# Scattering turned attention weights into DRAM by target, and fetching them with one load

## The diff under test

The scratch had the layout (source partition, target block, half, column), 2 x 128 x 4 x 2 x 256 floats with its two buffers. It becomes (source block, target partition, half, column). Each half is stored by four transfers in place of one; each takes the 32 partitions of one source block and writes its four target blocks to their 32 target rows each, in rows of 1 KB. The load of a phase becomes one transfer of 128 target partitions by four source blocks by 2 KB, in place of four transfers of 256 KB whose outermost dimension is the four target blocks. The counts that the waits use follow.

```diff
             def save_blocks(f, half):
+
                 sp.wait_ge(transposed, 2 * f + half + 1)
-                sp.dma_start(blocks_d[f % 2, :, :, half], blocks_half[:, half]
-                             ).then_inc(saved[half], 16)
+                for a in (0, 2, 1, 3):
+                    rows = slice(BLOCK * a, BLOCK * (a + 1))
+                    sp.dma_start(blocks_d[f % 2, a, :, half].rearrange("(b j) c -> j b c", b=BLOCKS),
+                                 blocks_half[rows, half]).then_inc(saved[half], 16)
 
             def move_blocks(f):
-
                 for half in range(2):
-                    sp.wait_ge(saved[half], 16 * (f + 1))
+                    sp.wait_ge(saved[half], 16 * BLOCKS * (f + 1))
                 if f:
                     sp.wait_ge(values_done, f)
                 else:
                     sp.wait_ge(xt_lo_done, CH)
-                width = GG * TH * NODES // BLOCKS
-                for a in range(BLOCKS):
-                    rows = slice(BLOCK * a, BLOCK * (a + 1))
-                    sp.dma_start(e_t[:, width * a:width * (a + 1)], blocks_d[f % 2, rows].rearrange("j b m c -> b j (m c)")
-                                 ).then_inc(moved, 16)
+                sp.dma_start(e_t[:, :].rearrange("p (a c) -> p a c", a=BLOCKS),
+                             blocks_d[f % 2].rearrange("a p m c -> p a (m c)")).then_inc(moved, 16)
@@ TensorE, values
-                    pe.wait_ge(moved, 16 * BLOCKS * (f + 1))
+                    pe.wait_ge(moved, 16 * (f + 1))
@@ VectorE, turn_blocks
-                    dve.wait_ge(saved[half], 16 * f)
+                    dve.wait_ge(saved[half], 16 * BLOCKS * f)
@@ kernel
-    blocks = nc.dram_tensor("blocks", [2, P, BLOCKS, 2, 2 * TH * BLOCK], F32, kind="Internal").ap()
+    blocks = nc.dram_tensor("blocks", [2, BLOCKS, P, 2, 2 * TH * BLOCK], F32, kind="Internal").ap()
```

## The program it belongs to

```python
q, k, v = (split_heads(x @ W.T) for W in (Wq, Wk, Wv))
a = einsum('bhnd,bhmd->bhnm', q, k) * 512 ** -0.5 + (adj + adj)[:, None]
a = where(any(a != 0, axis=-1, keepdims=True), a, -inf)
p = softmax(a, axis=-1); p = where(isnan(p), 0, p)
o = einsum('bhnm,bhmd->bhnd', p, v)
out = layernorm(x + merge_heads(o) @ Wo.T)      # all float32
```

## The kernel as it stood

| | |
|---|---|
| median of three runs | 2162.87 us (2161.1 to 2163.74) |
| profiled execution, its own time | 2158.4 us |
| its span | 2156.6 us |
| mean granted TensorE clock | 0.924 |
| PE, DVE, ACT, POOL busy | 85%, 74%, 65%, 42% |
| DMA | 382.52 MB, 177 GB/s |
| stores to the scratch | 254 issues of 512 KB, median 7.9 us to landing |
| loads from the scratch | 508 issues of 256 KB |

### Profiler output for the unedited kernel

One profiled execution on the slowest core, in us unless ns is written; L12 is line 12 of the kernel. 1 busy time (PEld: TensorE's weight loads), 2 busy tenths in 40 slices (PEclk: granted clock), 3 DMA queues, 4 the chain that ended last, 5 costly groups with the idle time before them and its releaser, 6 DMA issues. The chain is left out here.

```text
span 2156.6 us, 45319 instructions
## 1 busy us (share of the span) xinstructions
PE 1841.4 (85%) x14370; PEld 1479.6 (69%) x14370; DVE 1596.7 (74%) x5815; ACT 1398.7 (65%) x5134; POOL 905.7 (42%) x1516
## 2 busy tenths in 40 slices
PE   8888898889888888888888888898888988988885
PEld 6676676767676766766776766676666766766664
DVE  7777777777777777777777777777777777776774
ACT  6666666666666666666666666666666766666663
POOL 2244444444444444444444344444444444444432
PEclk9899999999999999999999999999998999999997
DMA  5455555555555555555555555545555555555443
GB/s 195 150 172 187 177 181 189 176 176 176 189 180 175 190 174 176 181 194 179 173 184 186 175 180 183 184 171 182 184 181 172 178 187 178 172 183 178 169 157 121
DMA packets 263183, 382.52 MB, mean 177 GB/s; under 512 B 12960, under 2 KB 143008, under 8 KB 262816
## 3 DMA queue, kind: packets, MB, share of 16 engines
q1 hardware_dynamic: 262368, 378.59, 51.6%
q10 hardware_dynamic: 576, 1.05, 0.1%
HBM read 212.86 MB, written 166.72 MB: 176 GB/s over the span
## 5 line engine op out<-in xcount | busy, mean ns | idle before, releaser
L700 ACT ACTIVATE e_sb<-neg_a,neg_max 128x128 f32<-128x128 f32 x2048 | 792.8, 391 | 157.5 <-DVE neg_max L852 157.5
L852 DVE CUSTOM_DVE_ANT_0 neg_a<-ps_s,adj_sb 128x128 f32<-128x128 f32 x2048 | 442.4, 286 | 237.7 <-PE ps_s L537 237.7
L470 PE MATMUL ps_w<-xt_hi,w_lo 128*128 128x512 f32 x1020 | 465.7, 457 | 0.0
L471 PE MATMUL ps_w<-xt_lo,w_hi 128*128 128x512 f32 x1020 | 443.2, 434 | 0.0
L557 PE MATMUL ps_o<-e_t,v_sb 128*32 128x128 f32 x4080 | 178.7, 329 | 299.2 <-DMA e_t<-blocks 299.2
L700 ACT ACTIVATION_READ_ACCUMULATOR e_sb<-neg_a,neg_max 128x1 f32 x2048 | 389.2, 190 | 0.0
L350 POOL TENSOR_TENSOR o_lo<-o_sb,o_hi 128x512 fp32r<-128x512 f32 x126 | 162.7, 1291 | 472.5 <-ACT o_sb L637 472.5
L557 PEld LDWEIGHTS ps_o<-e_t,v_sb 128*32 128x32 f32 x4080 | 137.5, 130 | 319.7 <-issue 318.1
L908 DVE STREAM_TRANSPOSE e_b<-e_sb 128x1024 f32<-128x1024 f32 x254 | 316.4, 1246 | 27.3 <-DVE e_sb L898 0.9
L366 POOL TENSOR_TENSOR x_sb<-y_sb,x_sb 128x512 f32<-128x512 f32 x122 | 155.0, 1270 | 415.9 <-ACT y_sb L637 415.9
L898 DVE SCALAR_TENSOR_TENSOR e_sb<-e_sb,r_inv 128x1024 f32<-128x1024 f32 x256 | 315.9, 1234 | 8.0 <-DVE r_inv L892 0.5
(11 more groups left out here) (104 smaller groups left out, 2861.6 us busy)
## 6 DMA issues: line engine op xcount, KB each, us to landing
blocks<-e_b SPq DMA_DIRECT2D x254, 512.0 KB, 7.9
e_t<-blocks SPq DMA_DIRECT2D x508, 256.0 KB
x_sb<-x SPq DMA_DIRECT2D x124, 256.0 KB, 6.6
out<-x_sb SPq DMA_DIRECT2D x124, 256.0 KB, 6.7
xt_raw<-xt SPq DMA_DIRECT2D x120, 256.0 KB, 6.4
adj_sb<-adj SPq DMA_DIRECT2D x32, 256.0 KB, 6.4
v_sb<-wk ACTq DMA_DIRECT2D x4, 256.0 KB, 6.3
neg_a<-xt SPq DMA_DIRECT2D x4, 256.0 KB, 5.9
```

The costliest lines, as they stand in the source:

```text
L470: pe.matmul(out, lhs_lo(c), rhs_hi(c), start=(c == 0), stop=False)
L471: pe.matmul(out, lhs_hi(c), rhs_lo(c), start=False, stop=False)
L700: last = act.activation(e_sb[:, i, h, :], neg_a[:, i, h, :], ACT.Exp, scale=-1.0, bias=neg_max[:, i, h:h + 1], accum_out=sums[:, i, h:h + 1])
L852: last = dve.tensor_tensor_reduce(out=neg_a[:, i, h, :], in0=ps_s[h][:, i * NODES:(i + 1) * NODES], in1=adj_sb[:, g % PAIR, i, :], scale=- ...
```

## On the chip

New time over old: 0.803, so faster.

The changed kernel takes 1737.28 us (median of four runs, 1735.29 to 1740.23) against 2163.3 us beside it: a ratio of 0.803, with a 95% interval of 0.8012 to 0.8048. Its profiled execution took 1735.29 us over a span of 1733.5 us, at a mean granted clock of 0.998.

The account below looks back on a forecast made before the run. The prediction took the phase without TensorE's wait as the bound, perhaps held a little longer by VectorE and ScalarE: 127 phases at 13.3 to 14.0 us plus some 60 us for the ends, 1750 to 1840; expected 1800 us, range 1745 to 1915.

Parts of the forecast that it names:

- The wait and the engines: TensorE's value products wait 299.2 us for the turned weights; old load uses about four of sixteen engines, new load all sixteen.
- its meeting with the next stores: Old load of turned weights: 1 MB needs about 10 us, and its last part then meets the next stores.
- When the weights land: Turned weights land 11 to 13 us after the turn, against about 20; the value products need them after about 14.5.
- a quarter of 10 us plus landing: Time of the new single load over 128 rows, using all sixteen engines where the old took about 10 us.
- The lower clock: TensorE's products behind the 3.31 us wait ran at clock 0.76; without the wait this goes and the clock is 1.00.
- 13.3 to 14.0 us: Length of each of 127 phases without the wait, 1690 to 1780 us in all.
- may hold it to a little more: VectorE and ScalarE may lengthen the 13.3 us phase a little; the phase range goes up to 14.0 us.
- some 60 us for the ends: Time outside the 127 phases, added to 1690 to 1780 us to give 1750 to 1840 us.
- the short phase of the old trace: Phase from 1000.63 to 1014.62 in the kernel before, less 0.66 us of wait: 13.3 us at clock 1.00.
- The other side: Stores from 32 source partitions crawl, load starts 13 us after the turn, phases 17.5 us: 2280 us; slower had chance 0.06.

## Looking back

### Why the prediction was wrong in its size, and right in its cause

**The outcome and its main cause.** The kernel fell from 2163.3 to 1737.28 us because the load of the turned weights no longer runs on four DMA engines, where its four transfers of 256 KB landed one behind the other, 2.6 us apart. With the kernel before's own stores and four loads, cut so that 32 and not 4 is their outermost dimension, the time was 1741.88 us. With the new stores and a scratch whose gaps keep 4 as the outermost dimension of the loads, it was 2164.72 us, against 1735.32 us without the gaps.

**The wait and the engines: right.** The forecast said that TensorE's 299.2 us of waiting would go and that the old load used about four of sixteen engines. The wait is 2.2 us after, and the DMA share behind the issue of the load is 0.25 in the kernel with the gaps, where each transfer lands in four parts; the changed load lands in 16. Of the old load's 14 us from issue to use the forecast gave about 10 to the bytes, which holds (four times 2.57 us), and laid the rest to its meeting with the next stores. That was little: the last transfer, which meets them, landed 3.2 us behind the one before it, 0.6 us more than the others. Most of the rest is at the start: the first transfer landed 5.2 us after its issue, 2.6 us more than a transfer takes behind another.

**When the weights land: right, in part by luck.** It said 11 to 13 us after the turn, against about 20 before, and needed after about 14.5. Measured in the median phase, they land 11.9 us after the turn, against 20.6 before, and are used after 13.7. The margin is thin, but it holds; TensorE waited for the load four times in 127 phases. The load itself takes 7.2 us to landing, more than "a quarter of 10 us plus landing" suggests; the stores, for whose landing the forecast gave no time, need only 2.2 us, and the last of them leaves 1.3 us after the turn, not 2.

**The lower clock: gone, but not a cost by itself.** The forecast counted on the full clock, and the clock is 0.998 after. In the kernel before the halved clock cost nothing, however: with six dummy products a phase to keep it up (0.973) that kernel took 2160.69 us, against 2157.12 us without them on the same chip. Its phase was the load, 13.72 us from issue to use, and another 2.56 us until the stores behind it had landed and the next load left; TensorE only waited. So the 133.0 us by which TensorE's instructions got shorter are no gain of their own.

**The sum: this is the step that failed.** The forecast put a phase at "13.3 to 14.0 us", since VectorE and ScalarE "may hold it to a little more", added some 60 us for the ends, and took 1800 us, with 1745 us as the low bound. The term that was mis-sized is this allowance of 0 to 0.7 us a phase; it measured nothing. The first scores begin at 18.24 us and the last at 1694.77 us, here in TensorE's timeline of the kernel after:

```profile
18.24 1.17 PE L536 MATMUL ps_s<-k_sb,q_sb 32*128 32x128 f32 x32
...
1694.77 1.17 PE L536 MATMUL ps_s<-k_sb,q_sb 32*128 32x128 f32 x32 [1.95 <-issue]
```

That is 13.20 us a phase over 127 phases, 1676.5 us, and 57 us for the ends. The ends were right. No other engine holds a phase: TensorE is busy 99% of the span, and with four of its 512-wide products a phase left out the kernel took 1664.65 us. VectorE waited about 0.5 us a phase for the scores. An extra reduction of 256 columns a phase there cost 2 to 5 us in all; only one of 1024 made it the limit (1806.34 us). So the short phase of the old trace, less its wait, was the forecast itself and not its lower end: 1690 and 60 make 1750 us, and the bound of 1745 left 5 us below that.

Even that phase was read a little long, at 13.3 us (13.33). Without a wait the values begin 1.10 us after the scores and not behind their full 1.17 us, so 117 of the 127 phases are 13.26 us, as eleven phases of the old trace already were. The first five and the last two are shorter (18.24 to 30.44 us, 12.2 us, is the first). Together that is 16 us, 1693 less 1676.5, and it put the time below the range.

**The other side.** The stores from 32 source partitions were feared to crawl below 40 GB/s. They land in 2.2 us, and with all loads spread the kernel with them took 1735.32 us, against 1741.88 us with the old stores and scratch.

### What to carry to other kernels

Look at the outermost dimension of both sides of a transfer: with 4 there, four loads in flight together moved 100 GB/s at a DMA share of 0.26 and landed one behind the other, and stores issued behind them landed later too. When a wait goes, look in the old trace for phases in which it did not occur, take them as the new phase, and lengthen it only by an engine whose busy time and waits in that phase leave no margin. An engine that waits for DMA in every phase can be given work, as long as it fits into the wait, or relieved of it, without any gain or loss in the time, so its slow clock there is no gain to count.

### What the runs showed of the hardware that was not expected

- A gap of one row (2 KB) behind every 32 in a DRAM source, with the same bytes, rows and destination, took the four loads together from 6.9 us to 13.5 us from the first issue to the last landing (medians), and the kernel from 1735.32 to 2164.72 us.
- Stores of 512 KB landed in 7.9 us beside a load on four engines and in 3.9 us beside the same load cut so that it runs on 16. Bytes cut from the load itself were worth 122 us; the same bytes on each of its engines, cut from other transfers, 16 us.
- The same stores on ScalarE's queue did not overtake the load, and the kernel took 2434.68 us: the next load, which waits for them, left 4.46 us behind the load's arrival in the median phase, against 2.56 us with one queue. How much of that is the later issue of the first half stays open.
